# A low-rank-adapted FP8 feed-forward kernel on one core: which batch gets its residual from VectorE and which from accumulating DMAs

### Which function is being tuned?

```python
# x: (8, 1024, 512) f32, cond: (8, 512)
def cond_layer(x, ada_emb):                 # first product, per batch its own matrix
    layer = base_layer[None] + einsum('bdr,bkr->bdk', x_a, x_b)   # rank 8, from a small MLP on ada_emb
    return x + einsum('btc,bco->bto', x, layer)

def ffn(y, weight, bias):                   # second product
    w_fp8, w_scale = quant_fp8(weight)      # one scale over the whole tensor
    y_fp8, y_scale = quant_fp8(y)           # one scale over all eight batches
    acc = y_fp8.astype(f32) @ w_fp8.astype(f32).T
    return (acc * (y_scale * w_scale) + bias).astype(bfloat16).astype(f32)

out = x + ffn(cond_layer(x, cond), weight, bias)
```

### What does the change do?

Batch 0 and batch 4 trade places. Batch 4 now has x copied to the output ahead of time and is added by accumulating DMAs, so that GpSimd's list is batches 1 to 4. Batch 0 has x loaded into SBUF, into the two buffers that were batch 4's. VectorE adds its pieces in the order of its instructions between the roundings of batch 2: two pieces after the rounding of that batch's chunks 0 and 1, two after that of chunks 2 and 3. The sync engine stores them plainly, the first of its list. The adds of batches 5 to 7 stay behind the last rounding.

```diff
-ADDED_HERE = (4, 5, 6, 7)
+ADDED_HERE = (0, 5, 6, 7)
...
-            home = {4: (resid_a[1], resid_a[2]), 5: (resid_a[3], resid_b[0]), 6: (resid_b[1], resid_a[0]),
+            home = {0: (resid_a[1], resid_a[2]), 5: (resid_a[3], resid_b[0]), 6: (resid_b[1], resid_a[0]),
                     7: (resid_b[2], resid_b[3])}
...
-            sp.dma_start(resid_a[1][:, :, :], x[4, :, 0:2, :]).then_inc(resid_in[0], 16)
-            sp.dma_start(resid_a[2][:, :, :], x[4, :, 2:4, :]).then_inc(resid_in[0], 16)
+            sp.dma_start(resid_a[1][:, :, :], x[0, :, 0:2, :]).then_inc(resid_in[0], 16)
+            sp.dma_start(resid_a[2][:, :, :], x[0, :, 2:4, :]).then_inc(resid_in[0], 16)
...
                 if t <= SHARED:
                     scale_here(y[:, t, 0:2, :])
                     round_up(y[:, t, 0:2, :])
+                    if t == 2:
+
+                        for p in range(2):
+                            add_x(0, p)
                     round_up(y[:, t, 2:4, :], there=KC - 1 + t)
+                    if t == 2:
+                        for p in range(2, KC):
+                            add_x(0, p)
...
-            for t in ADDED_HERE[:-1]:
+            for t in ADDED_HERE[1:-1]:
                 for p in range(KC):
                     add_x(t, p)
```

### What did one profiled run look like?

How to read it: one execution, slowest core, us unless ns; L and a number is a source line. 1 busy time by engine, 2 the same in 40 slices (tenths; PEclk the granted TensorE clock), 3 DMA queues, 4 the chain that set the end, 5 groups by cost and what they waited for, 6 DMA issues and landing times.

```text
span 298.6 us, 3321 instructions
## 1 busy us (share of the span) xinstructions
PE 276.7 (93%) x1301; PEld 192.0 (64%) x1307; DVE 185.2 (62%) x182; ACT 135.3 (45%) x124; POOL 34.6 (12%) x41
## 2 busy tenths in 40 slices
PE   0599799998999999999999999999999999999990
PEld 0466155657888887888888888888887544444440
DVE  2523012347787599957737837827714996999663
ACT  3435021335344635334434434533511699666661
POOL 1450000000000000000000000000000057991000
PEclk9999999999999999999999999999999999999996
DMA  7999999989990000299940000000693959999997
GB/s 239 372 413 424 421 420 410 399 289 435 424 403 2 0 2 1 68 496 316 369 160 0 0 0 0 0 0 0 233 360 125 387 104 256 275 230 284 387 418 319
DMA packets 12428, 70.49 MB, mean 236 GB/s; under 512 B 1776, under 2 KB 1776, under 8 KB 8064
## 3 DMA queue, kind: packets, MB, share of 16 engines
q1 hardware_dynamic: 10112, 61.93, 53.2%
q0 software_dynamic: 2304, 8.39, 12.1%
HBM read 53.53 MB, written 25.17 MB: 264 GB/s over the span
## 4 chain that ended last, share of the span: by engine, by line
PE 84%; DMA 9%; SPq 2%; DVE 1%; issue 1%; ACT 1%; DVEq 0%
PE ps L1056 51%; PE ps L1104 19%; DMA y<-in_w 9%; PE ps L881 4%; PE ps L944 3%; PE ps L1032 2%; PE ps L983 2%; PE ps L931 1%; SPq L293 1%; PE ps L1091 1%; SPq L277 1%; ACT y L539 0%; DVEq L52 0%; PE ps L952 0%; PE ps L990 0%
## 5 line engine op out<-in xcount | busy, mean ns | idle before, releaser
L1056 PE MATMUL ps<-part_hi,layer_hi 128*128 128x512 f32 x224 | 87.4, 390 | 0.9 <-DVE layer_lo L774 0.9
L1056 PE MATMUL ps<-part_lo,layer_hi 128*128 128x512 f32 x224 | 87.2, 389 | 0.0
L1056 PE MATMUL ps<-part_hi,layer_lo 128*128 128x512 f32 x224 | 87.2, 389 | 0.0
L1104 PE MATMUL ps<-y,w_q 128*128 128x512 bf16 x250 | 57.7, 387 | 0.5
L676 DVE TENSOR_REDUCE tile_max<-y (+1 forms) x31 | 37.2, 1215 | 32.8 <-ACT y L453 32.8
L1056 PEld LDWEIGHTS ps<-part_hi,layer_hi 128*128 128x128 f32 x224 | 42.1, 188 | 10.2 <-issue 1.7
L1056 PEld LDWEIGHTS ps<-part_hi,layer_lo 128*128 128x128 f32 x224 | 42.1, 188 | 8.9
L1056 PEld LDWEIGHTS ps<-part_lo,layer_hi 128*128 128x128 f32 x224 | 42.1, 188 | 8.4
L1104 PEld LDWEIGHTS ps<-y,w_q 128*128 128x128 bf16 x256 | 24.2, 96 | 33.7 <-DVE y L820 0.7
L443 ACT ACTIVATE part_hi<-y 128x2048 fp32r (+1 forms) x15 | 28.7, 1915 | 24.8 <-PE ps L1056 24.8
L453 ACT ACTIVATE y<-ps 128x1024 f32 (+1 forms) x31 | 31.2, 1015 | 17.5 <-PE ps L1056 17.5
(11 more groups left out here) (111 smaller groups left out, 199.2 us busy)
## 6 DMA issues: line engine op xcount, KB each, us to landing
y<-in_w SPq DMA_DIRECT2D x18, 1024.0 KB, 10.6
y<-in_x SPq DMA_DIRECT2D x6, 2048.0 KB, 10.2
out<-y POOLq DMA_DIRECT2D x12, 512.0 KB, 8.2
y<-in_x SPq DMA_DIRECT2D x4, 1024.0 KB, 12.3
resid_a<-in_x SPq DMA_DIRECT2D x4, 1024.0 KB, 6.2
resid_b<-in_x SPq DMA_DIRECT2D x4, 1024.0 KB, 7.9
out<-resid_a SPq DMA_DIRECT2D x8, 512.0 KB, 8.6
out<-resid_b SPq DMA_DIRECT2D x7, 512.0 KB, 6.1
```

What stands on the lines that cost most here:

```text
L1056: last = pe.matmul(ps[:, first_bank + c, :], w_part, x_part[h][:, k, :], start=(k == 0 and w_part is w_hi and x_part is part_hi), stop=(k ...
L1104: return pe.matmul(ps[:, 2 * j + h, :], w_q[:, k, P * j:P * (j + 1)], q(t, k, h), start=start, stop=stop)
```

### How fast was the old version?

| | |
|---|---|
| time, median of 3 runs | 300.32 us (300.18 to 301.34) |
| the profiled execution: time, and its span | 300.62 us, 298.6 us |
| mean granted TensorE clock in it | 0.992 |
| TensorE busy | 276.7 us, 93% |
| VectorE busy | 185.2 us, 62% |
| ScalarE busy | 135.3 us, 45% |
| GpSimd busy | 34.6 us, 12% |
| hardware queue (loads, copies, plain stores) | 61.93 MB, 53.2% of the 16 DMA engines' span |
| software queue (accumulating DMAs) | 8.39 MB, 12.1% |

### What was predicted before the run?

The prediction took the DMA engines, saturated until 296 us, to bound the kernel. A start 3.9 us later less 1.2 us given back made +2.7 us, so 303.0 us, range 300.3 to 304.6.

### Did it help?

The edit hardly moved the run time (+0.42%).

The changed kernel takes 301.86 us, median of 18 runs (301.24 to 303.25), against 300.53 us of the kernel before in the same sessions. The ratio is 1.0042, 95% interval 1.0028 to 1.0057: slower by 1.3 us. The profiled execution took 301.88 us, with a span of 299.8 us, 1.2 us more than before.

What follows compares the result with a forecast made beforehand.

Steps and rivals of the forecast that it cites:

- The DMA engines are the ones without slack, and TensorE is not slowed.: Last 60 us: DMA engines idle at 240 to 242 us, then share above 1 until 296; the product's end should not move.
- Work that starts later ends later.: DMA tail: the change takes no DMA work away and only changes when it can start; sum +2.7 us.
- The start is 3.9 us later.: First DMA work: batch 0's first store near 244.9 us instead of the first accumulating DMA issued at 240.99.
- About 1 us is given back (1.2 in the sum).: DMA tail: old start had small gaps, and stores mixed with accumulating DMAs pass somewhat better; -1.2 us in the sum.
- Eight batches of DMA work, one sum from the first issue on.: DMA tail: four accumulated batches at about 8.7 us and four stored at about 5.0 make 55 us, before and after.
- The other side: DMA tail: early stores pass in accumulating DMAs' shadow, five us leave the tail, end falls to 299.3 us; faster 0.11.

### Why was the prediction right in its way and too high in its size?

The main cause of the slower time: the DMA engines, not TensorE, set the end of this kernel. Letting VectorE and plain stores take batch 0 gives them their first work later. They leave 6.2 us unused between 240 and 250 us instead of 2.8, and have no slack afterwards to make it good. Of these 3.4 us, 2.5 came back because the accumulating DMAs took 33.6 us of the 16 engines instead of 36.1, and 0.3 us went to the plain queue. The sum, +1.2 us, is the difference of the two spans (298.6 and 299.8 us); rounded shares make it good to some tenths. The prediction had +2.7 us: its later start was 0.5 us too large, the return from cheaper DMAs 1.3 us too small, and the 0.3 us of the plain queue were missing.

- *The DMA engines are the ones without slack, and TensorE is not slowed.* Right. The last store is issued at 293.6 us in both kernels, and the span ends 5.0 us later before, 6.2 us after. With batch 1's accumulating DMAs left out of the kernel before, that wait was 3.2 us and the time 298.73 us, so 1.8 us of backlog were in the time before the change. (The share was not above 1 right from 242 us, as the prediction reads it, but 0.61 until 244.)
- *Work that starts later ends later.* Right, and shown by itself: with only the start of the accumulating DMAs held back to 247 us, all else as before, the kernel took 307.4 us, 6.7 us more.
- *The start is 3.9 us later.* Near in size to the 3.4 us of unused time, but by two errors that offset each other. The prediction compares issue with issue, and an accumulating DMA's packets begin later behind its issue (241.0 to about 242.8 us) than a plain store's (244.7 to about 245.5), so the DMA work began only 2.8 us later. The rest is a second gap of 0.7 us between 248 and 250 us, which the prediction doesn't have. The measure was the wrong one too. With batch 0's first two adds moved 2.4 us ahead against the rest of the work, the kernel took 302.49 us, no less than 301.86: the two stores were done before the next work came, and the hole only moved (6.5 us unused). What counts is the unused time, not the first issue.
- *About 1 us is given back (1.2 in the sum).* This is the term that was mis-sized most: 2.5 us came back. The prediction took one price for the accumulating DMAs, 241 GB/s, an average over stretches of different rates. In the changed kernel they ran at 277 GB/s between 258 and 262 us. With batch 0's stores moved to the tail, the same DMAs at the same times ran at 206 to 229 GB/s and took 37.4 us. With extra plain stores put in at the early times they took 34.9 us. So plain stores among the first accumulating DMAs went with a price lower by some 2.5 us. Stores that only come first don't seem to do it: where batch 1's accumulating DMAs were left out of the changed kernel, the early stores were over before the first accumulating DMA moved bytes, and a batch cost 9.5 us instead of 8.4. Each price is read from one profile. Why a packet then takes less time isn't known; over stretches of 4 us the DMA share was 1.01 to 1.09 in both cases, so it isn't a lack of packets. How much of the 2.5 us between the kernel before (36.1) and the changed one (33.6) is due to this isn't shown either, since before had no early stores and still was cheaper than 37.4.
- *Eight batches of DMA work, one sum from the first issue on.* Incomplete. With batch 1's accumulating DMAs left out of the changed kernel, the time was 301.66 us, only 0.2 us less, while the kernel before fell to 298.73. The omitted work lay ahead of a hole, and the three accumulated and three stored batches behind it (43.5 us of work) kept the DMA engines busy from about 255.5 to 298 us, as long as in the full changed kernel. Before, two accumulated and four stored batches lie there, about 4 us less. So batch 4's accumulating DMAs near the end are a second cost of the swap, hidden behind the first. At the cheaper rate of the full changed kernel (3.3 us less for the three batches) they would reach only about 295 us, an estimate, so here it is the first that shows, and that both kernels end together is partly chance.
- *The other side: that the early stores pass in the shadow of the accumulating DMAs and the end falls to the last add plus a bare landing.* The first half is partly so: the early stores are worth 6.5 us against storing batch 0 in the tail (308.39 us), through 2.6 us less unused and 3.8 us cheaper accumulating DMAs. But that only brings back most of what the swap costs. The accumulating DMAs are not held by their issue: in the changed kernel the last is issued at 271.7 us, and their packets run until about 287 us at a DMA share above 1. The end did not fall.

Taken together, the swap of roles with all plain stores in the tail is 7.7 us slower than before, and placing batch 0's adds between the roundings wins 6.5 us of it back.

### What carries over to other kernels?

When the DMA engines run full to the end, count what they leave unused before they fill up, stretch by stretch, and at each later hole add up the work released behind it; the largest of these sums is the end. By the estimate above, which no run shows by itself, one should give the costlier transfers to the batches that are ready first and the cheap ones to the last. Moving a transfer ahead pays only if something is there to fill the place that it leaves.

### What did the hardware show unexpectedly?

The rate of accumulating DMAs (bfloat16 from SBUF onto f32 in memory, 512 KB each) isn't one number. With the same issues at the same times it was 206 to 229 GB/s without plain stores among the first of them and 277 with them, at a DMA share of 1.01 to 1.09 in both. The higher rate lasts after the stores are through: 274 to 281 GB/s from 262 to 270 us. For batches of 2 MB that is 37.4 against 33.6 us of the 16 engines for four. Both rates also follow each other within one run without any plain store among them, as 246 to 250 and 250 to 262 us in the kernel before (225 to 238, then 261 to 280 GB/s), so plain stores can't be the only thing that sets it.
